# Written-out even and odd half steps for the attention of a four-layer token block, with the softmax scalings moved into the half that makes them

## The chip, the cores and the metric

One NeuronCore of a Trainium2 chip runs the whole kernel as one program. The metric is the device time of one execution in microseconds (us). TensorE multiplies, ScalarE (ACT), VectorE (DVE) and GpSimd (POOL) compute elementwise, SyncE (SP) only issues DMAs. Every engine works off its own instruction stream in order and waits on semaphores for the others.

## The reference, cut to what matters

Four layers are added to `x` (8 batches x 128 tokens x 512): a linear layer with gated low-rank adapters, a gated MLP with adapters, a linear layer with one weight per batch, and grouped-query attention over a paged cache. The change touches the attention alone:

```python
q = _rope(_rmsnorm(einsum('bsd,ed->bse', x, Wq)), pos)      # 32 query heads of 128
k = _rope(_rmsnorm(einsum('bsd,ed->bse', x, Wk)), pos)      # 8 key heads
v = einsum('bsd,ed->bse', x, Wv)
scores = einsum('bqhd,bkhd->bhqk', q, concat(k_cache, k)) * SCALE   # 512 cached + 128 new keys
probs = softmax(where(valid, scores, -1e30))
o = einsum('bhqk,bkhd->bqhd', probs, concat(v_cache, v))
x = x + o.reshape(b, s, 4096) @ Wo.T
```

## The kernel before, in words

All large products are split in two: a float32 factor is written as a rounded high part (made by ACT) and a low part, the difference (made by DVE, for the caches by POOL), and three matmuls replace one (high x high, high x low, low x high).

The attention is 32 **steps** `n` (4 blocks of two key heads x 8 batches), each of two **half steps**, one per key head with its four query heads: even (`s` = 0, group `i` = 2n) and odd (`s` = 1, group 2n+1). In half `i` the four engines work on three groups at once:

- group `i`: the scaled probabilities are transposed in five key tiles (`turn_probs`, PE L883), copied as high part by ACT (`high_probs` L1181) and low part by DVE (`low_probs` L1577), and weighed with the values (`weigh`, PE L898 to L901, three matmuls a tile). ACT and DVE take the sum (`high_o` L1213, `low_o` L1582), and PE multiplies it with Wo in the next half (`project_out`, 12 matmuls, lines L686 to L688), which waits for `o_taken`.
- group `i+1`: for four heads PE makes scores (`score` L866 to L871: three matmuls of 512 columns and one float32 product with the new keys, which the hardware runs as two of 128 columns), DVE masks them and takes the maximum (`mask_scores` L1566), ACT takes the exponential and its sum (`exp_scores` L1175), DVE inverts the sum (`invert_sum` L1571) and POOL scales (`scale_probs` L550). There are two score slots in PSUM, so a score waits for the exponential of two heads earlier.
- group `i+2`: PE projects the queries (`project_q`, 12 matmuls), ACT copies them (`take_raw_q` L1154), POOL and DVE rotate them (`sine_q` L544, `cosine_q` L1547, `sum_q` L1554 and L1555), PE transposes them (`turn_q` L855), and ACT and DVE take them out (`take_q` L1168 and L1169, `low_q` L1519). Even halves also rotate and transpose the new keys (`turn_k` L844, `take_k` L1163), odd halves project keys and values of step n+2 (`project_kv`, 12 matmuls; `take_kv` L1145 and L1147, `low_vn` L1513).

Transposed probabilities alternate between two PSUM banks `PT[0]` and `PT[1]`, and the transposed queries use `PT[1]` too, so `turn_q` waits until DVE has made the low part of tile 3. Queries, rotated keys and Wo products share a third bank `PJ`.

Cached keys and values come by SP: `load_step(m)` loads the rotation table and then, in `load_cache`, 32 DMAs of 32 KB (16 pages each of keys L425 and values L429). It starts when POOL has made the last low values from the buffer (`low_v` L562, waited for at L293). ACT rounds what came (`high_k` L1187, `high_v` L1192), POOL makes the low parts (`low_k` L557, `low_v`).

The order is written by hand: on every engine one function `half` is called twice a step. Steps 0 and 1, the last two, and the four around each of the three changes of block (phase -2 to 1: the last two steps of a block and the first two of the next) are unrolled, the others run in loops of two steps (`over_steps`). In these four, POOL loads the next block's weights (`next_weights` L334) and ACT and DVE split them in 20 pieces (`split_piece`, DVE L1467) at places that the table `SPLITS` gives, four to a half.

In `half` of the kernel before, POOL scales heads 0 to 2 of group `i+1` and starts with head 3 of the group that PE turns in this half; DVE takes the inverse for that head in the same way:

```python
scale_probs(j - 1, 1 - s, REP - 1)      # POOL, first work of a half
invert_sum(i, s, REP - 1)               # DVE, second work of a half
```

Of the kernel before, what the change touches and what calls it, by code (L numbers as in the profile page):

```python
# [45 lines left out]
def build(nc, a, out, x3_dram, turn_dram):  # L46
# [178 lines left out]
    with ExitStack() as ctx:  # L225
# [52 lines left out]
        q_cosine = sem("q_cosine")  # L278
# [61 lines left out]
        def more(n, ahead):  # L340
# [134 lines left out]
        def _(pool):  # L475
# [106 lines left out]
            for h in range(REP - 1):  # L582
                scale_probs(0, 0, h)
# [8 lines left out]
            def half(j, s, v, k, phase, blk):  # L592

                next_weights(phase, s, 0, blk)
                scale_probs(j - 1, 1 - s, REP - 1)
                if v is None:
                    return
                if k and s == 1:
                    rstd_k(k[0])
                low_v(*v)  # L600
                scale_probs(j, s, 0)
                next_weights(phase, s, 1, blk)
                if k:
                    sine_q(*k)
                    low_k(*k)
                scale_probs(j, s, 1)
                if k:
                    rstd_q(k[0], k[2])
                next_weights(phase, s, 2, blk)
                scale_probs(j, s, 2)  # L610

            def step(n, par, phase, k):
                last = not more(n, 1)
                m, j = n + 1, 2 * n + 1
                if more(n, 2):
                    load_tokens(n + 2, par)
                half(j, 1, (n, par, 1), (m, 1 - par, 0) if not last else None, phase, k)
                half(j + 1, 0, (m, 1 - par, 0) if not last else None, (m, 1 - par, 1) if not last else None, phase, k)
# [5 lines left out]
        def _(pe):  # L624
# [222 lines left out]
            def turn_q(m, s):  # L847
# [4 lines left out]
                elif s == 1:  # L852
                    pe.wait_ge(q_low, 1)
                for h in range(REP):
# [3 lines left out]
            def score(j, m, par, s, h):  # L858
# [10 lines left out]
                if h == 0 and s == 0:  # L869
                    pe.wait_ge(k_taken, m + 1)  # L870
# [3 lines left out]
            def turn_probs(i, s, t):  # L874
                if t == 1:
                    pe.wait_ge(q_low, min(i + 2, GROUPS) if isinstance(i, int) else i + 2)
# [48 lines left out]
            def half(i, n, par, s, scores, queries, out_rows, keys=None):  # L925

# [798 lines left out]
```

## Time and profile before

| | |
|---|---|
| median of three runs | 1559.12 us (1555.98 to 1559.24) |
| the profiled execution's own time | 1556.83 us |
| its span | 1555.1 us, 31398 instructions |
| busy: PE, PE weight load | 1448.4 us (93%), 1164.5 us (75%) |
| busy: DVE, ACT, POOL | 1035.2 (67%), 848.1 (55%), 615.2 us (40%) |
| mean granted TensorE clock | 0.986 |
| DMA | 112.43 MB, 72 GB/s |

The attention fills the span from about 400 us on. A matmul's busy time in this profile is longer than the time from its start to the next one's, since matmuls are pipelined: what PE loses is read from starts and from the idle time in brackets, not from busy shares. In a timeline a row gives start, duration, engine, line and operation, then written tensor <- read tensors, the count, and in brackets idle time before it and who ended it.

### The profile page before, as it was taken

Reading aid. Unit: us, or ns where it says so; the run is one execution under the profiler, and the core shown is the slowest. Engines: PE = TensorE matmul, PEld = TensorE weight load, DVE = VectorE, ACT = ScalarE, POOL = GpSimd, SP = SyncE. Lnnn points to the kernel's source line nnn. Section 1 sums busy time; section 2 is a strip of 40 time slices with the busy share of each in tenths; the row PEclk is TensorE's granted clock in tenths of the full one; section 3 lists DMA queues with packets and bytes.
Section 4 is the critical chain, followed back from the end, with each engine's and each line's share of the span. In section 5 each row is a group of like instructions: output and inputs, shape, how many; then the busy total and the mean of one; then the engine's idle time right before and its main releaser. Section 6 shows DMA issues by size and latency. Waiting matters only on the chain.

```text
span 1555.1 us, 31398 instructions
## 1 busy us (share of the span) xinstructions
PE 1448.4 (93%) x7328; PEld 1164.5 (75%) x7328; DVE 1035.2 (67%) x2072; ACT 848.1 (55%) x2167; POOL 615.2 (40%) x794
## 2 busy tenths in 40 slices
PE   6999998995799999999999989999999999999997
PEld 4467776994688888777788877778887777788885
DVE  4367786664576666777666667676666777666664
ACT  1111122343666666667666657676665767666663
POOL 1000000001455545554555455455455555555451
PEclk9999998997999999999999999999999999999999
DMA  9211112444122222322221132322222332122101
GB/s 221 67 47 38 40 41 77 154 149 138 49 49 52 52 66 76 105 79 75 53 52 51 51 106 75 104 50 53 64 54 77 102 83 71 52 52 52 51 10 54
DMA packets 128339, 112.43 MB, mean 72 GB/s; under 512 B 86946, under 2 KB 108451, under 8 KB 125523
## 3 DMA queue, kind: packets, MB, share of 16 engines
q1 hardware_dynamic: 115490, 73.03, 17.7%
q0 software_dynamic: 7408, 31.63, 6.4%
q10 hardware_dynamic: 5312, 6.29, 1.1%
q8 instruction: 52, 0.85, 0.2%
q14 instruction: 77, 0.62, 0.1%
HBM read 102.49 MB, written 8.39 MB: 71 GB/s over the span
## 4 chain that ended last, share of the span: by engine, by line
PE 69%; issue 8%; DVE 8%; POOL 7%; ACT 5%; DVEq 1%; DMA 1%; ACTq 1%; POOLq 0%
PE ps L686 12%; PE ps L688 12%; PE ps L687 11%; POOL part_s L544 5%; PE ps L883 5%; PE ps L738 4%; DVE pt_l L1577 3%; PE ps L901 3%; PE ps L701 2%; PE ps L898 2%; PE ps L899 2%; PE ps L868 2%; PE ps L866 2%; PE ps L871 2%; PE ps L867 2%
## 5 line engine op out<-in xcount | busy, mean ns | idle before, releaser
L550 POOL TENSOR_SCALAR prob<-prob,rden 128x640 f32<-128x640 f32 x256 | 205.7, 803 | 250.9 <-DVE rden L1571 250.9
L1175 ACT ACTIVATE prob<-ps,negmax 128x640 f32<-128x640 f32 x256 | 204.6, 799 | 181.4 <-DVE negmax L1566 181.0
L1577 DVE TENSOR_TENSOR pt_l<-ps,pt_h 128x512 fp32r<-128x512 f32 x320 | 215.3, 685 | 56.8 <-ACT pt_h L1181 56.7
L1566 DVE CUSTOM_DVE_ANT_0 ps<-ps,mask,rs_q 128x640 f32<-128x640 f32 x256 | 222.3, 887 | 12.7 <-issue 6.4
L1181 ACT CAST pt_h<-ps 128x512 fp32r<-128x512 f32 x320 | 175.4, 582 | 66.5 <-PE ps L883 66.5
L883 PE MATMUL ps<-ident,prob 128*128 128x128 f32 x1280 | 182.6, 273 | 5.8 <-POOL prob L550 5.8
L544 POOL TENSOR_TENSOR part_s<-q_raw,turn 128x512 f32<-128x512 f32 x64 | 83.3, 1302 | 261.6 <-ACT q_raw L1154 261.6
L883 PEld LDWEIGHTS ps<-ident,prob 128*128 128x128 f32 x1280 | 155.8, 140 | 39.7 <-POOL prob L550 6.5
L686 PE MATMUL ps<-w_h,x_hl 128*128 128x512 f32 x384 | 164.4, 428 | 6.3 <-DVE w_l L1467 3.5
L688 PE MATMUL ps<-w_h,x_hl 128*128 128x512 f32 x384 | 152.8, 398 | 0.0
L687 PE MATMUL ps<-w_l,x_hl 128*128 128x512 f32 x384 | 152.1, 396 | 0.0
L557 POOL TENSOR_TENSOR k_l<-kc,k_h 128x512 fp32r<-128x512 f32 x64 | 82.1, 1283 | 150.2 <-ACT k_h L1187 150.2
L866 PE MATMUL ps<-k_h,q_h 128*128 128x512 f32 x256 | 119.5, 467 | 4.5 <-ACT prob L1175 2.6
L871 PEld LDWEIGHTS ps<-k_new,q_t 128*128 128x128 f32 x512 | 96.3, 190 | 30.6 <-ACT k_new L1163 8.9
L898 PE MATMUL ps<-pt_h,v_h 128*128 128x512 f32 x256 | 111.5, 436 | 0.0
L686 PE MATMUL ps<-w_h,o_h 128*128 128x512 f32 x256 | 105.8, 413 | 4.4 <-DVE o_l L1582 3.2
L901 PE MATMUL ps<-pt_l,v_h 128*128 128x512 f32 x256 | 102.8, 402 | 1.4 <-DVE pt_l L1577 1.4
L871 PE MATMUL ps<-k_new,q_t 128*128 128x128 f32 x512 | 99.7, 276 | 4.6 <-ACT k_new L1163 4.6
L868 PE MATMUL ps<-k_h,q_l 128*128 128x512 f32 x256 | 101.6, 397 | 0.0
L867 PE MATMUL ps<-k_l,q_h 128*128 128x512 f32 x256 | 100.9, 394 | 0.0
L688 PE MATMUL ps<-w_h,o_l 128*128 128x512 f32 x256 | 100.4, 392 | 0.0
L687 PE MATMUL ps<-w_l,o_h 128*128 128x512 f32 x256 | 100.0, 391 | 0.0
(223 smaller groups left out, 3299.0 us busy)
## 6 DMA issues: line engine op xcount, KB each, us to landing
kc<-in_k_cache SPq DMA_DIRECT2D x512, 32.0 KB, 1.8
vc<-in_v_cache SPq DMA_DIRECT2D x512, 32.0 KB, 1.7
x_hl<-x_scratch POOLq DMA_DIRECT2D x30, 512.0 KB, 4.0
w_raw<-in_w SPq DMA_DIRECT2D x8, 1024.0 KB, 4.9
turn<-turn_scratch SPq DMA_DIRECT2D x32, 256.0 KB, 3.4
w_raw<-in_wq POOLq DMA_DIRECT2D x6, 1024.0 KB, 5.7
w_raw<-in_wo POOLq DMA_DIRECT2D x6, 1024.0 KB, 5.6
w_gu<-in_w_gu SPq DMA_DIRECT2D x11, 512.0 KB, 3.4
```

Source lines behind the costliest of these rows:

```text
L544: pool.tensor_tensor(part_s[:], q_raw[:], turn[par][:, 1:2, :].to_broadcast([P, REP, DH]), ALU.mult).then_inc(q_sine, 1)
L550: pool.tensor_scalar(prob[s][:, h], prob[s][:, h], rden[:, s, h:h + 1], 1.0, ALU.mult, ALU.mult).then_inc(prob_ready, 1)
L686: pe.matmul(to, ah, bh, start=pairs[1] and n == 0, stop=False)
L687: pe.matmul(to, ah, bl, start=False, stop=False)
L688: mm = pe.matmul(to, al, bh, start=False, stop=pairs[2] and n == len(pairs[0]) - 1)
L866: pe.matmul(to, q_h[s][:, h], k_h[s][:].rearrange("p j t -> p (j t)"), start=True, stop=False)
L871: pe.matmul(s_ps[:, slot, CACHED:KEYS], q_t[s][:, h], k_new[par][:, s], start=True, stop=True).then_inc(scored, 1)
L883: mm = pe.transpose(ps[:, PT[t % 2], h * T:(h + 1) * T], prob[s][:, h, c:c + P], ident[:])
L1175: act_e.activation(prob[s][:, h], s_ps[:, h % 2, 0:KEYS], ACT.Exp, bias=negmax[:, s, h:h + 1], scale=-1.0, accum_out=den[:, s, h:h + 1]).t ...
L1181: act_e.copy(pt_h[(s + t) % 2][:], ps[:, PT[t % 2]]).then_inc(pt_high, 1)
L1566: dve.tensor_tensor_reduce(x, x, mask[par][:], rs_q[:, s, h:h + 1], 3.4e38, ALU.add, ALU.min, negmax[:, s, h:h + 1]).then_inc(masked, 1)
L1577: dve.tensor_tensor(pt_l[x][:], ps[:, PT[t % 2]], pt_h[x][:].bitcast(F32), ALU.subtract).then_inc(pt_low, 1)
```

## The change

`half` is replaced by `half_even` and `half_odd` on POOL, PE, ACT and DVE, each with its own order. All four scalings of a group, and all four inverses, now stand in the half that makes the scores. On PE two scores stand ahead of the first two turns of the probabilities; `project_out` is third in even halves and first in odd ones; `turn_q` comes last but one. `take_kv` is cut into `take_v`, `take_raw_k` and `square_k`, `take_q` into `take_q` and `copy_q`, DVE's `rotate_k` into `turn_k_parts` and `sum_k`. Nobody waits for the new semaphore `q_high`; DVE's `low_q` waits for `q_taken` as before, and PE now also waits for `q_taken`. The token load of POOL moves from the start of a step to the end of its even half. The 20 weight pieces are spread otherwise. No arithmetic is added or left out. Of the diff, the table, PE, and the even halves of ACT and DVE (without the lines of the old `half`, which is printed above):

```diff
         SPLITS = {
-            (-2, 0): ((), (), ((W_KV, 0),), ((W_KV, 1),)),
-            (-2, 1): (((W_KV, 2),), ((W_KV, 3),), ((W_Q[0], 0), (W_Q[0], 1)), ((W_Q[0], 2), (W_Q[0], 3))),
-            (-1, 0): ((), ((W_Q[1], 0),), ((W_Q[1], 1),), ((W_Q[1], 2), (W_Q[1], 3))),
-            (0, 0): tuple(((W_O[0], c),) for c in range(KD)),
-            (0, 1): ((), ((W_O[1], 0),), ((W_O[1], 1),), ((W_O[1], 2), (W_O[1], 3))),
+            (-2, 0): ((), (), ((W_KV, 0),), ((W_KV, 1), (W_KV, 2))),
+            (-2, 1): (((W_KV, 3),), ((W_Q[0], 0),), ((W_Q[0], 1), (W_Q[0], 2)), ((W_Q[0], 3),)),
+            (-1, 0): tuple(((W_Q[1], c),) for c in range(KD)),
+            (0, 0): (((W_O[0], 0), (W_O[0], 1)), ((W_O[0], 2),), ((W_O[0], 3),), ()),
+            (0, 1): (((W_O[1], 0), (W_O[1], 1)), ((W_O[1], 2),), ((W_O[1], 3),), ()),
         }
...
+                    pe.wait_ge(q_taken, j + 1)
+                    if s == 0:
+                        pe.wait_ge(k_taken, m + 1)
...
+                    queries = min(i + 2, GROUPS) if isinstance(i, int) else i + 2
+                    pe.wait_ge(q_low, queries)
+                    pe.wait_ge(q_taken, queries)
...
+            def half_even(i, n, par, scores, queries, out_rows):
                 if scores:
                     score(*scores, 0)
+                    score(*scores, 1)
+                turn_probs(i, 0, 0)
+                turn_probs(i, 0, 1)
                 if out_rows:
                     project_out(*out_rows)
-                turn_probs(i, s, 0)
-                turn_probs(i, s, 1)
-                if scores:
-                    score(*scores, 1)
+                weigh(i, n, par, 0, 0)
+                turn_probs(i, 0, 2)
+                weigh(i, n, par, 0, 1)
                 if queries:
                     project_q(*queries, 0, 2)
-                weigh(i, n, par, s, 0)
-                turn_probs(i, s, 2)
+                turn_probs(i, 0, 3)
                 if queries:
                     project_q(*queries, 2, KD)
-                weigh(i, n, par, s, 1)
-                turn_probs(i, s, 3)
-                weigh(i, n, par, s, 2)
-                turn_probs(i, s, 4)
+                weigh(i, n, par, 0, 2)
+                turn_probs(i, 0, 4)
                 if scores:
                     score(*scores, 2)
+                weigh(i, n, par, 0, 3)
+                weigh(i, n, par, 0, 4)
                 if queries:
-                    turn_q(queries[0], s)
-                weigh(i, n, par, s, 3)
-                weigh(i, n, par, s, 4)
-                if queries and s == 0:
                     turn_k(queries[0])
+                    turn_q(queries[0], 0)
+                if scores:
+                    score(*scores, 3)
+            def half_odd(i, n, par, scores, queries, out_rows, keys):
+                if out_rows:
+                    project_out(*out_rows)
+                if scores:
+                    score(*scores, 0)
+                    score(*scores, 1)
+                turn_probs(i, 1, 0)
+                turn_probs(i, 1, 1)
+                if queries:
+                    project_q(*queries, 0, 2)
+                weigh(i, n, par, 1, 0)
+                turn_probs(i, 1, 2)
+                if queries:
+                    project_q(*queries, 2, KD)
+                weigh(i, n, par, 1, 1)
+                turn_probs(i, 1, 3)
+                if scores:
+                    score(*scores, 2)
+                weigh(i, n, par, 1, 2)
+                turn_probs(i, 1, 4)
+                if scores:
+                    score(*scores, 3)
+                weigh(i, n, par, 1, 3)
+                if queries:
+                    turn_q(queries[0], 1)
+                weigh(i, n, par, 1, 4)
                 if keys:
                     project_kv(*keys)
-                if scores:
-                    score(*scores, 3)
...
-                act_e.copy(q_h[s][:], ps[:, PT[1]])
+                act_e.copy(q_h[s][:], ps[:, PT[1]]).then_inc(q_high, 1)
+            def copy_q(m, s):
+                act_e.wait_ge(q_turned, 2 * m + s + 1)
+                wait(act_e, scored, 8 * m + 4 * s - 4)
                 act_e.copy(q_t[s][:], ps[:, PT[1]]).then_inc(q_taken, 1)
...
+            def half_even(i, v, k, phase, blk):
+                high_probs(i, 0, 0)
+                high_probs(i, 0, 1)
+                if k:
+                    high_k(*k)
                 if v:
                     high_v(*v)
+                    exp_scores(i + 1, 1, 0)
+                for u, c in splits(phase, 0)[0]:
+                    split_piece(u, c, blk)
                 if v:
+                    exp_scores(i + 1, 1, 1)
+                high_probs(i, 0, 2)
+                for u, c in splits(phase, 0)[1]:
                     split_piece(u, c, blk)
+                high_probs(i, 0, 3)
+                if k:
+                    take_raw_q(k[0], 0)
+                high_probs(i, 0, 4)
+                for u, c in splits(phase, 0)[2]:
                     split_piece(u, c, blk)
                 if k:
+                    square_q(k[0], 0)
+                high_o(i)
+                if k:
+                    take_k(k[0], k[1])
+                    take_q(k[0], 0)
+                for u, c in splits(phase, 0)[3]:
+                    split_piece(u, c, blk)
+                if k:
+                    copy_q(k[0], 0)
+                if v:
+                    exp_scores(i + 1, 1, 2)
+                    exp_scores(i + 1, 1, 3)
+            def half_odd(i, v, k, phase, blk, keys):
...
+            def half_even(i, scores, queries, out_rows, phase, blk):
+                low_probs(i, 0, 0)
+                low_probs(i, 0, 1)
                 if scores:
                     mask_scores(*scores, 0)
                 if out_rows:
                     add_out(*out_rows)
                 if scores:
                     mask_scores(*scores, 1)
+                if queries:
+                    turn_k_parts(queries[0], queries[1])
+                if scores:
+                    invert_sum(i + 1, 1, 0)
+                if queries:
+                    sum_k(queries[0])
+                low_probs(i, 0, 2)
+                for u, c in splits(phase, 0)[0]:
+                    split_piece(u, c, blk)
+                for u, c in splits(phase, 0)[1]:
+                    split_piece(u, c, blk)
+                low_probs(i, 0, 3)
+                if queries:
                     set_mask(queries[0], queries[1])
                 if scores:
+                    invert_sum(i + 1, 1, 1)
                 if queries:
                     cosine_q(*queries)
+                low_probs(i, 0, 4)
+                if queries:
+                    sum_q(queries[0], 0)
+                if scores:
+                    mask_scores(*scores, 2)
+                low_o(i)
+                for u, c in splits(phase, 0)[2]:
                     split_piece(u, c, blk)
+                if scores:
+                    mask_scores(*scores, 3)
+                if queries:
+                    low_q(queries[0], 0)
+                if scores:
+                    invert_sum(i + 1, 1, 2)
+                for u, c in splits(phase, 0)[3]:
+                    split_piece(u, c, blk)
+                if scores:
+                    invert_sum(i + 1, 1, 3)
+            def half_odd(i, scores, queries, out_rows, phase, blk, keys):
```

**PE, end of the even half, in the loop of steps** (`q_h`, `q_l`: queries of the group being scored; `q_rot`: those of the next; `prob_97`: scaled probabilities of group i; `pt_h`, `pt_l`: their transposed parts). Before:

```order
L883 MATMUL ps<-ident,prob_97 128x128 x4
L288 REGISTER_ALU
L866 MATMUL ps<-k_h_127,q_h_119 128x512
L867 MATMUL ps<-k_l_129,q_h_119 128x512
L868 MATMUL ps<-k_h_127,q_l_121 128x512
L871 MATMUL ps<-k_new_103,q_t_102 128x128
L848 REGISTER_ALU
L851 ISA
L855 MATMUL ps<-ident,q_rot 128x128 x4
L897 REGISTER_ALU
L898 MATMUL ps<-pt_h_109,v_h_130 128x512
```

Now, from the same score on:

```order
L896 MATMUL ps<-k_new_103,q_t_102 128x128
...
L925 MATMUL ps<-pt_h_109,v_h_130 128x512
L926 MATMUL ps<-pt_h_109,v_l_132 128x512
L928 MATMUL ps<-pt_l_111,v_h_130 128x512
...
L925 MATMUL ps<-pt_h_108,v_h_130 128x512
L926 MATMUL ps<-pt_h_108,v_l_132 128x512
L928 MATMUL ps<-pt_l_110,v_h_130 128x512
...
L866 MATMUL ps<-ident,k_rot 128x128 x2
L873 ISA
L878 MATMUL ps<-ident,q_rot 128x128 x4
```

The turn of the queries has moved behind the products of tiles 3 and 4 and behind the turn of the keys.

**POOL, even half, in the loop** (`prob_98`: group i+1; `prob_97`: group i). Before:

```order
L569 DMA x_hl_105<-x_scratch 128x1024
L548 ISA
L550 TENSOR_SCALAR prob_97<-prob_97,rden 128x640
L516 ISA
L288 REGISTER_ALU
L519 TENSOR_SCALAR ms<-ss_k 128x2
L520 ISA
L521 TENSOR_TENSOR rs_k<-ms,neghalf 128x2
L560 REGISTER_ALU
L288 REGISTER_ALU
L562 TENSOR_TENSOR v_l_133<-vc_59,v_h_131 128x512
```

Now, at the end of the even half:

```order
L535 TENSOR_SCALAR rs_q<-ms 128x4
L548 REGISTER_ALU
L550 TENSOR_SCALAR prob_98<-prob_98,rden 128x640
L548 REGISTER_ALU
L550 TENSOR_SCALAR prob_98<-prob_98,rden 128x640
L288 ISA
L569 DMA x_hl_105<-x_scratch 128x1024
```

The last scaling of a group has left the head of the next half, and the token load has gone behind it.

**DVE, end of the even half, in the loop.** Before:

```order
L1577 TENSOR_TENSOR pt_l_110<-ps,pt_h_108 128x512
L1543 ISA
L1547 TENSOR_TENSOR ps<-ps,turn_117 128x512
L1554 TENSOR_TENSOR q_rot<-ps,part_s 128x4x64
L1555 TENSOR_TENSOR q_rot<-ps,part_s 128x4x64
L1574 REGISTER_ALU
L1577 TENSOR_TENSOR pt_l_111<-ps,pt_h_109 128x512
L1574 REGISTER_ALU
L1577 TENSOR_TENSOR pt_l_110<-ps,pt_h_108 128x512
```

Now:

```order
L1685 TENSOR_TENSOR pt_l_110<-ps,pt_h_108 128x512
L1682 REGISTER_ALU
L1685 TENSOR_TENSOR pt_l_111<-ps,pt_h_109 128x512
L1611 ISA
L1611 TENSOR_SCALAR mask_78<-iota,len_f 128x512
L1679 RECIPROCAL rden<-den 128x1
L1651 ISA
L1655 TENSOR_TENSOR ps<-ps,turn_117 128x512
L1682 REGISTER_ALU
L1685 TENSOR_TENSOR pt_l_110<-ps,pt_h_108 128x512
L1662 TENSOR_TENSOR q_rot<-ps,part_s 128x4x64
L1663 TENSOR_TENSOR q_rot<-ps,part_s 128x4x64
```

The low parts of tiles 3 and 4 no longer stand behind the rotated queries' sum, which is now last.

## Rows read from the trace of the kernel before

**Rows 1.** Windows: length, busy PE, PEld, DVE, ACT, POOL, clock; steady step, block changes

```profile
563.46:598.53 35.07, 33.98 (x183) 28.32 (x182) 23.61 (x55) 22.55 (x61) 18.30 (x23) 1.00 0.21 52
...
598.53:745.70 147.17, 139.14 (x722) 113.14 (x721) 107.36 (x237) 100.66 (x264) 78.65 (x97) 1.00 0.30 87
885.90:1037.70 151.80, 141.36 (x724) 114.54 (x722) 107.52 (x237) 100.55 (x264) 78.63 (x97) 0.99 0.30 85
1177.90:1327.90 150.00, 139.65 (x723) 113.22 (x721) 107.27 (x237) 100.65 (x264) 78.62 (x97) 1.00 0.30 85
```

**Rows 2.** Waits of PE from 400 to 1540 us: total, times, longest

```profile
PE ps L855 <- DVE pt_l L1577: 36.2, 62, 1.0
PE ps L883 <- POOL prob L550: 5.8, 3, 2.2
PE ps L871 <- ACT k_new L1163: 4.6, 10, 0.8
```

**Rows 3.** Timeline of PE: the turn of the queries in an odd and an even half

```profile
574.73 0.40 PE L868 MATMUL ps<-k_h,q_l 128*128 128x512 f32 x1
574.97 0.39 PE L871 MATMUL ps<-k_new,q_t 128*128 128x128 f32 x2
575.84 0.66 PE L855 MATMUL ps<-ident,q_rot 128*128 128x128 f32 x4 [0.48 <-DVE pt_l L1577]
576.25 0.48 PE L898 MATMUL ps<-pt_h,v_h 128*128 128x512 f32 x1
...
593.67 0.39 PE L871 MATMUL ps<-k_new,q_t 128*128 128x128 f32 x2
594.67 0.55 PE L855 MATMUL ps<-ident,q_rot 128*128 128x128 f32 x3 [0.61 <-DVE pt_l L1577]
```

**Rows 4.** Timelines of ACT, POOL and DVE in that even half: the query chain

```profile
590.92 0.59 ACT L1154 COPY q_raw<-ps 128x512 f32<-128x512 f32 x1 [0.29 <-PE ps L688]
591.85 1.28 POOL L544 TENSOR_TENSOR part_s<-q_raw,turn 128x512 f32<-128x512 f32 x1 [3.69 <-ACT q_raw L1154]
593.61 0.41 DVE L1555 TENSOR_TENSOR q_rot<-ps,part_s 128x256 f32<-128x256 f32 x1
593.94 1.28 DVE L1577 TENSOR_TENSOR pt_l<-ps,pt_h 128x512 fp32r<-128x512 f32 x2
```

**Rows 5.** Timeline of ACT and DVE: taking the sum out

```profile
780.02 0.69 DVE L1582 TENSOR_TENSOR o_l<-ps,o_h 128x512 fp32r<-128x512 f32 x1 [0.31 <-ACT o_h L1213]
...
597.11 0.60 ACT L1213 CAST o_h<-ps 128x512 fp32r<-128x512 f32 x1
```

**Rows 6.** The page's costliest groups: total, mean ns, idle before

```profile
L550 POOL TENSOR_SCALAR prob<-prob,rden 128x640 f32<-128x640 f32 x256 | 205.7, 803 | 250.9 <-DVE rden L1571 250.9
L1175 ACT ACTIVATE prob<-ps,negmax 128x640 f32<-128x640 f32 x256 | 204.6, 799 | 181.4 <-DVE negmax L1566 181.0
```

**Rows 7.** Timelines at a block's first step: DVE, POOL

```profile
908.62 0.89 DVE L1566 CUSTOM_DVE_ANT_0 ps<-ps,mask,rs_q 128x640 f32<-128x640 f32 x1 [3.21 <-issue]
...
909.81 0.80 POOL L550 TENSOR_SCALAR prob<-prob,rden 128x640 f32<-128x640 f32 x1 [3.77 <-DVE rden L1571]
```

**Rows 8.** Timelines of POOL and SP, and the page's DMA part: one cache load

```profile
803.42 1.28 POOL L562 TENSOR_TENSOR v_l<-vc,v_h 128x512 fp32r<-128x512 f32 x1
...
805.77 0.33 SPq L425 DMA_DIRECT2D kc<-in_k_cache  x1
...
832.54 0.37 SPq L429 DMA_DIRECT2D vc<-in_v_cache  x1
...
vc<-in_v_cache SPq DMA_DIRECT2D x512, 32.0 KB, 1.7
```

**Rows 9.** Timelines of DVE and POOL: weight splits, alone and beside a scaling

```profile
643.74 0.68 DVE L1467 TENSOR_TENSOR w_l<-w_raw,w_h 128x512 fp32r<-128x512 f32 x1
667.33 1.15 DVE L1467 TENSOR_TENSOR w_l<-w_raw,w_h 128x512 fp32r<-128x512 f32 x1
...
667.13 0.81 POOL L550 TENSOR_SCALAR prob<-prob,rden 128x640 f32<-128x640 f32 x1
```

More of the change, by code:

```diff
@@ L614, in step @@
                 m, j = n + 1, 2 * n + 1
[L615 to L618, printed above, removed]
+                half_even(j, (n, par, 1), (m, 1 - par, 0) if not last else None,
+                          (n + 2, par) if more(n, 2) else None, phase, k)
+                half_odd(j + 1, (m, 1 - par, 0) if not last else None, (m, 1 - par, 1) if not last else None, phase, k)
             over_steps(pool, step)
@@ L1242, in half @@
+                high_probs(i, 1, 4)
+                for u, c in splits(phase, 1)[2]:
+                    split_piece(u, c, blk)
+                if v:
+                    exp_scores(i + 1, 0, 2)
+                if k:
+                    take_q(k[0], 1)
+                    copy_q(k[0], 1)
+                if v:
+                    exp_scores(i + 1, 0, 3)
+                high_o(i)
+                for u, c in splits(phase, 1)[3]:
                     split_piece(u, c, blk)
-                high_o(i)
@@ new lines, in half_even @@
+                if scores:
[5 more added lines that the diff above has]
+                for u, c in splits(phase, 0)[3]:
+                    split_piece(u, c, blk)
+                if scores:
+                    invert_sum(i + 1, 1, 3)
+            def half_odd(i, scores, queries, out_rows, phase, blk, keys):
+                if out_rows:
+                    add_out(*out_rows)
+                if scores:
+                    mask_scores(*scores, 0)
+                low_probs(i, 1, 0)
+                if scores:
+                    mask_scores(*scores, 1)
+                    invert_sum(i + 1, 0, 0)
+                low_probs(i, 1, 1)
+                for u, c in splits(phase, 1)[0]:
+                    split_piece(u, c, blk)
+                low_probs(i, 1, 2)
+                if queries:
+                    cosine_q(*queries)
+                low_probs(i, 1, 3)
@@ L1640, in half @@
                 if queries:
-                    low_q(queries[0], s)
-                for u, c in splits(phase, s)[3]:
+                    sum_q(queries[0], 1)
+                for u, c in splits(phase, 1)[1]:
                     split_piece(u, c, blk)
+                low_probs(i, 1, 4)
                 if scores:
-                    invert_sum(i + 1, 1 - s, 2)
+                    invert_sum(i + 1, 0, 1)
+                    invert_sum(i + 1, 0, 2)
+                    mask_scores(*scores, 3)
+                for u, c in splits(phase, 1)[2]:
+                    split_piece(u, c, blk)
+                if queries:
+                    low_q(queries[0], 1)
+                if scores:
+                    invert_sum(i + 1, 0, 3)
                 low_o(i)
@@ L1648, in half @@
                     low_vn(*keys)
-                if scores:
-                    mask_scores(*scores, 3)
+                for u, c in splits(phase, 1)[3]:
+                    split_piece(u, c, blk)
             def step(n, par, phase, k):
```

161 lines of the change are left out of this document (86 added, 75 removed).

## The prediction

> **What bounds the kernel now.** I read the windows first, stage by stage. The work before the attention is not touched; it counts only as a constant. In the attention PE is busy 33.98 of the 35.07 us of a steady step, DVE 23.61, ACT 22.55 and POOL 18.30 [rows 1]. So PE sets the time, and only what PE waits for can be won. The windows also show where it waits more: the three stretches of four steps around a change of block take 147.17, 151.80 and 150.00 us [rows 1], 448.97 in all, and twelve steady steps are 420.84, so these stretches lose 28.1 us beyond what every step loses.
>
> The list of PE's waits says what each step loses: 62 times, so once in every half that turns queries, the turn waits for DVE's low part of tile 3, 36.2 us in total. Then come 5.8 us before the turn of the probabilities (POOL's last scaling) and 4.6 us for the new keys [rows 2]. The timeline gives the true price of the first. Starts of 512-column matmuls are 0.23 us apart (574.73, then 574.97), and each 128-column one takes 0.11, so after the pair of 574.97 the turn could start at 575.19; it starts at 575.84, 0.65 late. In the even half it could start at 593.89 and starts at 594.67, 0.78 late [rows 3]. That is 1.43 us a step, and each restart loses some 0.06 more: 1.55. PE's own work is therefore 35.07 - 1.55 = 33.5 us a step.
>
> The wait is a matter of order, not of load. ACT copies the queries at 590.92, POOL's sine part ends at 593.13, DVE's sum of both parts at 594.02, and only then come the low parts of tiles 3 and 4, the first of which PE waits for [rows 4].
>
> **The change, part by part.** I laid the new order out by hand for one steady step: PE's places from 0.23 us a matmul and 0.11 a small one (a score 0.91, four turns 0.44, a tile's products 0.69, a projection 2.76), the others behind it with the durations of the rows.
>
> *Turn of the queries, even half.* Between the end of the query projection and the turn of keys and queries PE now has three tiles' products, four turns and a score: 2.07 + 0.44 + 0.91 = 3.42 us. The chain copy, sine, sum took 594.02 - 590.92 = 3.10 us, and starts about 0.27 after PE's last matmul, 3.37. The low part of tile 4 stands ahead of the sum on DVE and may push it by 0.1. So the 0.78 shrinks to between 0 and 0.1. The low part of tile 3 is made some 3 us earlier than PE needs the bank.
>
> *Odd half.* There PE has three tiles' products, eight turns and two scores in between, 2.07 + 0.88 + 1.82 = 4.77 us, against 3.37 and a mask (0.89, [rows 7]), 4.3. The 0.65 goes to zero.
>
> *Product with Wo.* In the odd half it now comes first. From the end of the even half's last products PE has 0.22 + 0.44 + 0.91 = 1.57 us of work; ACT's copy 0.60 and DVE's low part 0.69 [rows 5] with some 0.35 of hand-over make 1.64. A new wait of 0.1.
>
> *Scalings one half early.* A turn of group i+1 needs the mask 0.89, the exponential 0.80, an inverse and POOL's scaling 0.80 of head 3 [rows 6, 7], some 3.4 us with the hand-overs. In the odd half PE covers it with the product with Wo and two scores, 4.6 us; ACT holds the third exponential back behind the copies of the queries, which costs 0.5 of the difference. In the even half the last score is three pieces and 3.45 us of work earlier, then two scores more. Nothing there. In a steady step this part gains nothing either: PE did not wait for the scaling except three times [rows 2]. Its cover is the two scores put ahead of the turns; without them 1.8 us a half would be gone and PE would wait about 0.5 there.
>
> *What is late next.* PE waits now also for `q_taken`, but ACT gives it ahead of the `q_low` that stands beside it: nothing. The splitting of ACT's and DVE's functions moves no work. Rating the new waits at 0.2 us a step (bounds 0 and 0.7, the upper if each of the three hand-overs is 0.2 longer than read), a step takes 33.7 to 33.8 us, 1.3 less, and 31 steps gain **40 us** (bounds 25 and 48).
>
> *Changes of block, 28.1 us.* At the second and third block DVE stands still for 3.21 us for nothing but its own instructions, and POOL's last scaling, held by DVE, comes 3.77 us late [rows 7]; PE loses up to 2.2 [rows 2]. I expect DVE's stop to stay, but now the scalings are done, and PE has two scores, eight turns and the product with Wo (5.5 us) before it needs a low part that DVE has at about 4 us in a steady half: 7.2 with the stop, of which the second tile's slack takes most. Perhaps 0.5 stays of 2. The weight splits before delayed the new keys (4.6 us over ten waits [rows 2]); now the copy of the keys stands ahead of the last splits. But 20 pieces of 0.68 us [rows 9] a block on DVE have to go somewhere: in phase 0 three stand between the low parts of tiles 2 and 3, 2.0 us against 1.5 of room, and five in the odd half of phase -2 push the low queries to the next half's first score. I count 4 us a block as left, 12 of 28: **16 us** gained (bounds 6 and 24).
>
> POOL's moved token load is one DMA a step, issued some 19 us later and needed 11 us after that: nothing, as long as it lands within these 11. Start and end of the attention: the first turn has one more score ahead (-1), the last two halves have no projections to hide behind (+1): 0, within 2.
>
> *Sum.* 1556.8 (the profiled execution's own; the median of the runs is 1559.1, 0.15% higher) - 40 - 16 = **1501 us**.
>
> *A rule against it.* A split beside a scaling took 1.15 us where one alone takes 0.68 [rows 9]. The Trainium skill (SBUF - State Buffer, "Who interferes with whom") says that a VectorE instruction with both inputs in SBUF and a GpSimd instruction that reads SBUF exclude each other for a whole instruction; by that rule, the trace agrees. It turns the spread of splits and the rotated keys, now beside a scaling, into a rival below.
>
> The 3.21 us stop is bound up with leaving a loop. The Trainium skill (Runtime: NRT & Kernel Launch, "Instruction fetch mechanics") says that a taken branch whose target is not in the loaded pages waits for a fetch; by it the stops stay, since the change keeps the loops.
>
> **The rivals.**
>
> *Part of the waits comes back* (0.17). Three new places have slack between -0.1 and +0.5 us. For: all are worked out from single rows, and all in one half hang on the query chain. Against: the chain consists of fixed durations, and no wait stands inside it but its own hand-overs. If each half keeps 0.35 us, 31 steps gain 22 and the blocks 10: 1525 us.
>
> *VectorE and POOL shut each other out* (0.07). A collision costs 0.47 (1.15 - 0.68). For: 60 pieces and six rotated-key instructions a step now stand nearer to scalings. Against: before the low part of tile 2 DVE has over 1 us of room. If all 60 pieces pay on PE's path, 28 us; the blocks gain nothing and 12 are lost: 1529 us.
>
> *The cache load becomes the bound: slower* (0.04). The low values end at 804.70, SP begins at 805.77, issues until 832.54, and the last lands 1.7 us later [rows 8]: 29.5 us. ACT now rounds keys and values one behind the other early in the even half, ahead of the exponential, and POOL makes the low values again: 0.6 + 0.6 + 1.3 + 0.2 more, a ring of 32.2 us, where PE needs 33.7. In the order before, the keys were rounded behind tile 2, after POOL's low values, so the ring had more room. It decides from a load of 28.3 us on; this one took 26.8. If loads took 30.5 us, steps would last 35.9: 31 x 0.8 more, and the blocks gain 10: 1572 us. Against: nothing in the rows is that slow.
>
> *The block changes lose nothing any more* (0.05): 1501 - 12 = 1489 us.
>
> *The change doesn't do what it says*: the early copy of the high queries frees nobody, for `low_q` still waits for both copies. That is in the sum.
>
> **How the numbers follow.** Forecast 0.67, its own range 1490 to 1513. With 0.17 for waits that return and most of the rivals around them, the range is 1487 to 1527; outside lie half of the 1489 case, half of the contention case, the ring, and the tails. Runs of this kernel differ by about 0.2%, which is what a measurement can tell from no change. Only the ring, and a mishap like it, is slower: 0.04. The same within 0.2%: 0.01. Faster: 0.95.
>
> **What would show it.** Right: the wait of the query turn for the low part falls from 36.2 us to under 8; a steady step is 33.5 to 34.0 us; the turn's releaser becomes the sum of the queries, and the product with Wo waits some 0.1 for the low sum; the wait for POOL's scaling at block changes is below 1 us while DVE's 3 us stop stays. Wrong: a steady step above 34.4 us, a wait of ACT for a cache load, or over 8 us lost at a block change.

## The result and the profile after

| | before | after |
|---|---|---|
| median | 1557.55 us (1554.39 to 1559.24) | 1496.99 us (1493.94 to 1499.42) |
| profiled execution | 1556.83 us | 1494.56 us |
| its span | 1555.1 us | 1492.9 us |

Both medians are of four runs; that of the kernel before has one run more than the 1559.12 us above. The ratio is 0.9612, with a 95% interval of 0.9583 to 0.9642: faster by 61 us. The time lies 4 us below the forecast of 1501.

The windows of the changed kernel, one steady step and the three stretches of four steps around a change of block, have the columns of [rows 1]:

```profile
554.63:588.26 33.63, 33.63 (x182) 28.33 (x180) 23.59 (x54) 22.27 (x62) 18.39 (x24) 1.00 0.21 55
588.26:725.20 136.94, 135.86 (x722) 113.05 (x720) 105.91 (x236) 99.15 (x266) 79.49 (x98) 1.00 0.32 93
859.80:997.46 137.66, 136.23 (x722) 112.85 (x720) 106.67 (x236) 99.16 (x265) 79.47 (x98) 1.00 0.32 93
1132.03:1269.50 137.47, 136.03 (x722) 112.88 (x720) 106.49 (x236) 99.33 (x266) 79.50 (x98) 1.00 0.32 93
```

A step takes 33.63 us and PE is busy in all of it; before it took 35.07. 31 steps give 31 x 1.44 = 44.6 us. The three stretches last 412.07 us, 8.5 beyond twelve steady steps, where 28.1 were lost: 19.6 us. Together that is 64.2, and the spans differ by 62.2; by subtraction the missing 2.0 us lie at the start and the end of the attention. The other engines do what they did (DVE 23.59 against 23.61 us a step): waits went, and no work.

PE's waits from 400 to 1490 us (total, times, longest) answer to [rows 2]:

```profile
PE ps L928 <- DVE pt_l L1685: 3.7, 5, 1.2
PE ps L708 <- DVE o_l L1690: 1.9, 2, 1.4
PE ps L889 <- DVE q_l L1625: 1.9, 4, 1.2
PE ps L925 <- ACT pt_h L1242: 1.4, 3, 0.8
PE ps L889 <- ACT prob L1236: 1.1, 1, 1.1
PE ps L708 <- DVE w_l L1573: 0.8, 4, 0.2
PE ps L866 <- DVE q_rot L1663: 0.7, 4, 0.2
```

None occurs 62 times, or 31. The wait of the query turn, 36.2 us, is gone, and so is that for the scaling. The end of an even half shows how, in PE's timeline:

```profile
789.32 0.39 PE L896 MATMUL ps<-k_new,q_t 128*128 128x128 f32 x2
789.46 0.47 PE L925 MATMUL ps<-pt_h,v_h 128*128 128x512 f32 x1
...
790.70 0.40 PE L928 MATMUL ps<-pt_l,v_h 128*128 128x512 f32 x1
790.93 0.38 PE L866 MATMUL ps<-ident,k_rot 128*128 128x128 f32 x2
791.15 0.60 PE L878 MATMUL ps<-ident,q_rot 128*128 128x128 f32 x4
...
792.50 0.50 PE L708 MATMUL ps<-w_h,o_h 128*128 128x512 f32 x1
```

and in ACT's and DVE's timelines of the same half:

```profile
787.69 0.59 ACT L1211 COPY q_raw<-ps 128x512 f32<-128x512 f32 x1 [0.80 <-PE ps L710]
791.13 0.59 ACT L1280 CAST o_h<-ps 128x512 fp32r<-128x512 f32 x1 [0.55 <-PE ps L928]
...
790.39 0.41 DVE L1663 TENSOR_TENSOR q_rot<-ps,part_s 128x256 f32<-128x256 f32 x1
791.75 0.69 DVE L1690 TENSOR_TENSOR o_l<-ps,o_h 128x512 fp32r<-128x512 f32 x1
```

The query chain runs from 787.69 to 790.80, 3.11 us as in [rows 4] (3.10), and the turn starts at 791.15, 0.35 after it. The low sum ends at 792.44, and the product with Wo starts 0.06 later. Neither has brackets: PE waits for neither.

### The profile page after: what moved, and what is told of

It is laid out like the page before. It is cut to its first block and busy times, and to the rows that moved or that the text cites. A ratio compares the mean times of both kernels' runs of the same rounds, so it can differ in the third digit from the quotient of the medians.

```text
span 1492.9 us, 31588 instructions
## 1 busy us (share of the span) xinstructions
PE 1432.6 (96%) x7328; PEld 1162.8 (78%) x7328; DVE 1030.6 (69%) x2072; ACT 838.7 (56%) x2167; POOL 620.4 (42%) x794
## 5 line engine op out<-in xcount | busy, mean ns | idle before, releaser
L550 POOL TENSOR_SCALAR prob<-prob,rden 128x640 f32<-128x640 f32 x256 | 212.3, 835 | 243.6 <-DVE rden L1679 243.4
L1242 ACT CAST pt_h<-ps 128x512 fp32r<-128x512 f32 x320 | 184.5, 588 | 221.9 <-PE ps L910 221.0
L1674 DVE CUSTOM_DVE_ANT_0 ps<-ps,mask,rs_q 128x640 f32<-128x640 f32 x256 | 226.6, 886 | 20.4 <-PE ps L896 17.8
L708 PE MATMUL ps<-w_h,x_hl 128*128 128x512 f32 x384 | 160.6, 418 | 6.3 <-DVE w_l L1573 3.5
L710 PE MATMUL ps<-w_h,x_hl 128*128 128x512 f32 x384 | 152.5, 397 | 0.0
L889 PE MATMUL ps<-k_h,q_h 128*128 128x512 f32 x256 | 117.1, 457 | 4.8 <-ACT prob L1236 2.3
L926 PE MATMUL ps<-pt_h,v_l 128*128 128x512 f32 x256 | 100.4, 392 | 0.0
```

The source lines that it names most:

```text
L550: pool.tensor_scalar(prob[s][:, h], prob[s][:, h], rden[:, s, h:h + 1], 1.0, ALU.mult, ALU.mult).then_inc(prob_ready, 1)
L708: pe.matmul(to, ah, bh, start=pairs[1] and n == 0, stop=False)
L710: mm = pe.matmul(to, al, bh, start=False, stop=pairs[2] and n == len(pairs[0]) - 1)
L889: pe.matmul(to, q_h[s][:, h], k_h[s][:].rearrange("p j t -> p (j t)"), start=True, stop=False)
L1242: act_e.copy(pt_h[(s + t) % 2][:], ps[:, PT[t % 2]]).then_inc(pt_high, 1)
L1674: dve.tensor_tensor_reduce(x, x, mask[par][:], rs_q[:, s, h:h + 1], 3.4e38, ALU.add, ALU.min, negmax[:, s, h:h + 1]).then_inc(masked, 1)
```

## The experiments

Steady steps are read from the start of the product with Wo to the next one of the same half, as above. A half is named by the product that opens the stretch: "even" runs from the product in the even half to the one in the odd half (12.89 us in a steady step), "odd" from there to the next even one (20.75 us). Excess at a block is what the four steps around its change take beyond four steady ones. Ratios are to the kernel before; those of the changed kernel are 0.9612, and 0.9616 in a repeat beside the last pair of experiments.

### Undoing one part of the new order

**The turn of the queries back behind the third score.** This gives up the cover of two tiles' products.

```diff
                     score(*scores, 2)
+                if queries:
+                    turn_q(queries[0], 0)
                 weigh(i, n, par, 0, 3)
...
                     turn_k(queries[0])
-                    turn_q(queries[0], 0)
```

> The changed kernel with one edit on PE: in the even half the turn of the queries stands right behind the third score again (as before), ahead of the products of tiles 3 and 4. Theory (the place of the turn is what won the time): in the trace of the changed kernel the third score ends at 789.5 and the rotated queries are ready at 790.8, so PE waits 1.3 us in each even half: 31 x 1.3 = 40 us, about 1537 us, waits for q_rot and not for pt_l. Rival (the earlier low parts on DVE alone freed the turn, PE's place is free): within 5 us of 1497.

Measured: 1560.76 us, ratio 1.0037 [1.0019, 1.0055], a step of 35.58 us, against the 1537 us expected. Both of PE's waits in its timeline:

```profile
776.54 0.39 PE L896 MATMUL ps<-k_new,q_t 128*128 128x128 f32 x2
778.25 0.65 PE L878 MATMUL ps<-ident,q_rot 128*128 128x128 f32 x4 [1.33 <-DVE q_rot L1664]
...
781.03 0.39 PE L896 MATMUL ps<-k_new,q_t 128*128 128x128 f32 x2
781.68 0.50 PE L708 MATMUL ps<-w_h,o_h 128*128 128x512 f32 x1 [0.26 <-DVE o_l L1691]
```

From start to start 1.71 us pass where two small matmuls need 0.22: 1.49 lost. Ahead of the product with Wo 0.65 us pass for the same 0.22: 0.43 lost, more than the 0.26 in brackets. Together that is 1.92 of the 1.95 us that the step lost. The second wait comes from the same move, as ACT's and DVE's timelines show:

```profile
780.32 0.59 ACT L1281 CAST o_h<-ps 128x512 fp32r<-128x512 f32 x1 [2.52 <-PE ps L928]
```

```profile
780.93 0.69 DVE L1691 TENSOR_TENSOR o_l<-ps,o_h 128x512 fp32r<-128x512 f32 x1 [2.06 <-ACT o_h L1281]
```

Both stood idle for PE's products. The four matmuls of the turn now stand ahead of these products and no longer behind them, where they covered the copy and the low sum. So the place of this turn is worth more than the whole gain, and I had priced it too low: it paid for a second wait.

**DVE's sum of the queries ahead of the low parts of tiles 3 and 4, as before.** PE's order stays new.

```diff
-                low_probs(i, 0, 3)
...
                     cosine_q(*queries)
-                low_probs(i, 0, 4)
-                if queries:
                     sum_q(queries[0], 0)
+                low_probs(i, 0, 3)
+                low_probs(i, 0, 4)
```

> The changed kernel with one edit on DVE: in the even half the cosine and the sum of the queries stand ahead of the low parts of tiles 3 and 4 again. Theory (the low parts behind the query chain are the other half of the old wait): low part 3 would end at about 791.4 where PE needs it at 789.9, so 1.5 us a step, 46 us, about 1543 us, the wait now at the products of tile 3. Rival (only PE's order matters, since the turn now comes late): within 5 us of 1497.

Measured: 1543.12 us, ratio 0.9914 [0.9884, 0.9944], a step of 35.17 us. PE's timeline:

```profile
770.12 0.40 PE L926 MATMUL ps<-pt_h,v_l 128*128 128x512 f32 x1
771.80 0.50 PE L928 MATMUL ps<-pt_l,v_h 128*128 128x512 f32 x1 [1.28 <-DVE pt_l L1685]
```

The size came out as expected. The low part stands behind the sum, the sum behind POOL's sine part, and PE meets the low part at the next product instead of at the turn. The move on PE alone would only have changed the place of the wait.

Both edits touch the even half. That the turn of the odd half, 0.65 us of the old loss, no longer waits is read from the list of PE's waits; no run undoes it alone.

**The last scaling and inverse back at the head of the next half.**

```diff
             def half_even(j, v, k, x, phase, blk):
+                scale_probs(j - 1, 0, 3)
...
-                    scale_probs(j, 1, 3)
```

(the odd half and DVE's `invert_sum` alike)

> The changed kernel with the last head's inverse (DVE) and scaling (POOL) put back at the start of the next half. Theory: in the even half POOL then does it behind the low values and the query norms, ready at about 813.6 where the fourth transposition of the first turn stands at 812.8: 0.85 us a step, 26 us, about 1523 us; nothing in odd halves. Rival (the prediction's sentence that this part gains nothing in a steady step): 1497 to 1501 us, with 2 us a block change lost.

Measured: 1544.36 us, ratio 0.9913 [0.9883, 0.9942], 21 us more than the 1523 of my theory. Steady steps take 34.65 and 35.1 us by turns, 34.88 on average, so 1.25 more than in the changed kernel; the first of the four unrolled steps at the second and the third change of block takes 39.9 and 39.8 instead of 34.4 and 34.2, and the three stretches lose 19.6 us against 8.5. The timelines of POOL and PE give the cause:

```profile
755.49 0.19 POOL L530 TENSOR_SCALAR ms<-ss_q 128x4 f32<-128x4 f32 x1 [1.43 <-ACT junk L1192]
755.77 1.04 POOL L532 TENSOR_TENSOR ms<-ms,neghalf 128x4 f32<-128x4 f32 x1
...
757.39 0.80 POOL L550 TENSOR_SCALAR prob<-prob,rden 128x640 f32<-128x640 f32 x1 [0.19 <-issue]
...
758.25 0.77 PE L910 MATMUL ps<-ident,prob 128*128 128x128 f32 x5 [1.02 <-POOL prob L550]
```

At the end of an odd half POOL makes the norms of the queries, which wait 1.43 us for ACT's squares; ACT's new order puts these last. A scaling behind them starts at 757.39, and PE, after two scores, is at its turns. In the changed kernel the scaling stands ahead of the norms. So the early scaling is what allows the squares to be late, and what takes 11 us off the block changes. About 3.4 of these 11 are the clock: two waits of 3.96 and 3.77 us for the scaling are each followed by 3.4 us at a granted clock of 0.50.

**The first score of the odd half ahead of the product with Wo.**

```diff
+                if scores:
+                    score(*scores, 0)
                 if out_rows:
                     project_out(*out_rows)
                 if scores:
-                    score(*scores, 0)
```

> The changed kernel with one edit on PE: in the odd half the first score stands ahead of the product with Wo, as before. Theory (the late turn of the queries is paid for by the product with Wo put ahead of the scores): the odd half's first score would start at 792.5 and DVE ends the low queries at 794.4, so PE waits 1.9 us in each odd half, 31 x 1.9 = 58 us, about 1555 us, the wait named q_l. Rival (two scores ahead of the turns, not the place of the product, are the cover): within 5 us of 1497.

Measured: 1586.27 us, ratio 1.0207 [1.0179, 1.0235], 31 us more than expected. PE waits for the low queries as foreseen (`PE ps L889 <- DVE q_l L1626`, 59.5 us over 35 times), and where the granted clock is 1.00 a step takes 35.5 us, the expected 33.63 + 1.9. The rest is the clock, here in PE's timeline and the windows (columns of [rows 1]):

```profile
532.27 0.64 PE L889 MATMUL ps<-k_h,q_h 128*128 128x512 f32 x1 [1.82 <-DVE q_l L1626]
532.71 0.63 PE L890 MATMUL ps<-k_l,q_h 128*128 128x512 f32 x1
533.13 0.63 PE L891 MATMUL ps<-k_h,q_l 128*128 128x512 f32 x1
```

```profile
475.00:510.50 35.50, 33.67 (x182) 28.22 (x181) 23.29 (x55) 22.19 (x62) 18.42 (x23) 1.00 0.20 54
...
532.50:535.90 3.40, 3.40 (x10) 2.73 (x10) 0.17 (x1) 0.02 (x1) 2.07 (x3) 0.50 0.28 59
```

After the wait of 1.82 us the granted clock is 0.50 for 3.4 us, the 1.2 GHz level, and matmul starts are 0.42 to 0.43 us apart instead of 0.23. I counted 20 such stretches behind 425 us, 72.6 us in all, against 2 with 10.6 us in the kernel before and 2 with 10.8 us in the changed one. A stretch at half the clock loses half its length, and half of the 61.8 us more is 31, the missing amount.

### One part alone, in the kernel before

**Only the turn of the queries late** (behind tile 4's products), and **only the scalings and inverses early**:

```diff
-                if queries:
-                    turn_q(queries[0], s)
                 weigh(i, n, par, s, 3)
                 weigh(i, n, par, s, 4)
+                if queries:
+                    turn_q(queries[0], s)
```

> The kernel before with one edit on PE: the turn of the queries behind the products of tiles 3 and 4 in both halves. Theory (the orders belong together): the wait for pt_l, 36.2 us, goes, but the low queries now come 1.0 us after the next half's first score wants them and the sum's low part later too, so an odd half loses 1.0 to 1.5 us: 1550 to 1565 us. Rival (moving the turn on PE is enough): 31 x 1.4 less, about 1514 us.

```diff
-                scale_probs(j - 1, 1 - s, REP - 1)
...
                 scale_probs(j, s, 2)
+                scale_probs(j, s, 3)
```

(DVE's `invert_sum` for head 3 moves likewise to the end of the half)

> The kernel before with only the scalings (and inverses) of the fourth head moved one half early. Theory: a steady step gains nothing, and DVE's inverse now waits for the exponential ahead of the next mask, up to 0.3 us a step lost; 4 to 6 us gained at the two block changes with the 3.2 us stop: 1551 to 1565 us. Rival (the early scaling is the main gain): 1530 us or less.

Measured: 1589.25 us, ratio 1.0218 [1.0198, 1.0237], step 35.64; and 1585.4 us, ratio 1.0193 [1.0174, 1.0212], step 36.14. PE's waits from 400 to 1560 us, first with the late turn, then with the early scaling:

```profile
PE ps L866 <- DVE q_l L1519: 26.0, 28, 0.9
PE ps L901 <- DVE pt_l L1577: 17.7, 35, 1.2
```

```profile
PE ps L855 <- DVE pt_l L1577: 39.6, 62, 2.0
PE ps L686 <- DVE acc L1589: 14.4, 29, 2.7
```

With the late turn its wait is gone, but the low queries come too late for the next half's first score and DVE's low parts, still behind the sum, for their products. With the early scaling alone the old wait stays (39.6 us) and a new one joins it: the last inverse, now at the end of a half, holds DVE until ACT's exponential is done (DVE's wait of that kind grew from 47.1 to 109.6 us), and PE then waits for DVE to have added up the Wo product. I had expected 1550 to 1565 us for the one and 1551 to 1565 for the other, so both came out over 20 us slower than expected: of the late turn I had named the wait for the low queries and not that for the low parts (17.7 us), of the early scaling I had put the inverse at up to 0.3 us a step, where the step lost 1.07. Two parts that alone make the kernel slower by 34 and 30 us belong to a change that gains 61.

### The splits of the weights

**The old table in the new order**, only the five rows of `SPLITS`:

> The changed kernel with the old table of weight splits. The four steps at each change of block now lose 2.4, 3.2 and 3.0 us over steady ones. Theory (the new halves, not the new table, won the 19 us): the loss stays within 8 to 15 us in all, 1494 to 1503 us; the even half of phase 0, which now lasts 14.42 us for 12.89, gets shorter because its first two pieces no longer stand together. Rival (the table won it): 20 us or more lost, 1509 us or more.

Measured: 1507.72 us, ratio 0.9676 [0.9640, 0.9713]; steady step 33.60; excess at the blocks 22.0 us against 8.5. PE's timeline in phase 0:

```profile
691.44 0.38 PE L896 MATMUL ps<-k_new,q_t 128*128 128x128 f32 x2
694.32 0.50 PE L708 MATMUL ps<-w_h,o_h 128*128 128x512 f32 x1 [2.50 <-DVE w_l L1573]
```

The same place with the new table:

```profile
688.70 0.50 PE L928 MATMUL ps<-pt_l,v_h 128*128 128x512 f32 x1 [0.51 <-DVE pt_l L1685]
689.37 0.44 PE L866 MATMUL ps<-ident,k_rot 128*128 128x128 f32 x2 [0.17 <-DVE q_rot L1663]
...
691.37 0.50 PE L708 MATMUL ps<-w_h,o_h 128*128 128x512 f32 x1 [0.21 <-DVE w_l L1573]
```

The odd half of phase 0 now begins with the new block's Wo, and the old table makes its last piece at the end of the even half. So with the new order and the old table only 6.1 of the 19.6 us at the blocks are won, and 13.5 hang on the table. Of the 13.5, about 5 are the clock: each of the three waits of 2.5 us is followed by 3.4 us at a granted clock of 0.50. The expectation of 8 to 15 us of loss is refuted. The 22.0 us are what the rival said (20 or more), and the time is 1 us short of its 1509.

**Two of these pieces a half earlier.** In the later blocks, two pieces of `W_O[0]` go to the odd half of phase -1:

```diff
+            later = {(-1, 1): ((), (), ((W_O[0], 0),), ((W_O[0], 1),)), (0, 0): ((), ((W_O[0], 2),), ((W_O[0], 3),), ())}
```

> The changed kernel with another place for two of W_O[0]'s pieces at the later three blocks: they go to the odd half of phase -1 (third and fourth place), so that only one of the remaining two stands between DVE's low parts of tiles 2 and 3 in the even half of phase 0. Theory (those three pieces make that half 14.42 us long instead of 12.89): the half returns to 12.9 to 13.1, 3 x 1.4 = 4 us less, about 1493 us. Rival (the odd half of phase -1 now loses as much): no change against the changed kernel run beside it.

> The changed kernel once more, unedited, beside the run above on the same chip: 1494 to 1500 us.

Measured: 1497.36 and, for the changed kernel again, 1497.46 us. The even half of phase 0 fell from 14.42 to 13.48 us, and the odd half of phase -1 rose from 20.75 to between 21.3 and 21.7. Against the 1493 us expected nothing was gained, as the rival said: in these two places the pieces cost about the same.

### The cache load

**Six of the sixteen page numbers are read twice on SP**, in the changed kernel and in the one before. Output and transfers are unchanged.

```diff
                     page = sp.value_load(ids[0:1, ds(2 * NB + b * NPAGE + j, 1)], min_val=0, max_val=63)
+                    if j % 3 == 0:
+                        page = sp.value_load(ids[0:1, ds(2 * NB + b * NPAGE + j, 1)], min_val=0, max_val=63)
```

> The changed kernel with six page numbers of each cache load read twice by SP, which stretches the 26.6 to 28.4 us of issuing to some 30 to 33 us; no other engine does more. Theory (the ring low values, load, high keys, high values, low values has a period of load + 5.4 us, so its margin is 1 to 2 us): a step of load + 5.4 where that is over 33.6, for a load of 31.5 us 36.9 us and about 1595 us, ACT waiting for the keys' DMA. Rival (the load is hidden anyway): within 5 us of 1497.

> The same edit on the kernel before. Theory: there the keys are rounded 2.7 us after the low values of the same half, so the load has 35.1 + 2.7 - 1.1 - 1.7 = 35 us: a load of 30 to 33 us changes nothing, within 5 us of the kernel before. Rival (any longer load costs time in both): slower by the same as the changed kernel.

Measured: the changed kernel 1559.63 us, ratio 1.0033 [1.0016, 1.0049]; the one before 1554.42 us, ratio 1.0001 [0.9983, 1.0018]. Loads take 29.6 to 31.9 us in both, some 3 more. ACT's timeline in the changed kernel, slowed:

```profile
770.66 0.62 ACT L1250 CAST k_h<-kc 128x512 fp32r<-128x512 f32 x1 [4.23 <-DMA kc<-in_k_cache]
771.19 0.62 ACT L1255 CAST v_h<-vc 128x512 fp32r<-128x512 f32 x1
```

The same edit costs 62 us in the new order and nothing in the old: the mechanism of the slower rival is there. Steady steps vary from 33.6 to 37.4 us and average 35.1, near the 30.0 + 5.4 = 35.4 us of the ring (low values, load, rounding, low values again) for the median load; 36 of the 62 us fall in the three stretches around block changes. Part of the 62 is the clock: in the attention five stretches of 3.4 or 6.8 us, 23.9 in all, ran at a granted clock of 0.50, which is 12 us at most. I had expected 1595 from loads of 31.5 us; their median was 30.0. Unslowed, the ring's end in the changed kernel reads (SP, then ACT):

```profile
784.16 0.33 SPq L425 DMA_DIRECT2D kc<-in_k_cache  x1
...
810.99 0.37 SPq L429 DMA_DIRECT2D vc<-in_v_cache  x1
```

```profile
814.13 0.63 ACT L1248 CAST k_h<-kc 128x512 fp32r<-128x512 f32 x1
```

With 1.7 us to land [rows 8] the cache is there at 812.7, and ACT rounds it at 814.13: 1.4 us of room.

That is the room of one load. Issuing took from 26.6 to 28.4 us in the changed kernel, and behind the late or long loads nothing was left. ACT waited three times for cached keys, 1.3 us in all, here behind the longest load:

```profile
1222.70 0.62 ACT L1248 CAST k_h<-kc 128x512 fp32r<-128x512 f32 x1 [0.38 <-DMA kc<-in_k_cache]
```

In the kernel before there is no such wait in the attention.

## Why the prediction was right, and where not

**The bound and the steady step: right, the term too small.** The wait of the query turn was the loss, and it was a matter of order. The forecast was 1.3 us a step and 40 us, the chip gave 1.44 and 44.6. The step that failed is "rating the new waits at 0.2 us a step": there are none. The forecast's 33.5 us for PE's own work was itself 0.1 too small (33.63 without a wait), so the step missed by 0.1 and not by 0.2. For the turn of the even half I had counted 3.42 us of PE work and left out the turn of the keys, which stands ahead of it (0.22); the slack is 0.35 where 3.42 - 3.37 gave 0.05 at best. For the product with Wo PE's work came out at the forecast 1.57 (790.93 to 792.50), but the hand-overs were 0.35 in my sum and only 0.20 before ACT in the timeline, so 1.51 stand against 1.57. The expected signs "the turn's releaser becomes the sum of the queries" and "the product with Wo waits some 0.1" did not appear. A slip without effect: between the odd half's last score and its end I counted 3.45 us of PE work, but tile 3's products and the turn of the queries stand there too, so it is 4.58.

**Scalings one half early: a step that failed.** I wrote that this part gains nothing in a steady step, its cover being the two scores ahead of the turns. It was read from the old order. Within the new one it is worth 1.25 us a step, nearly the whole gain, since ACT's squares and POOL's norms moved behind it; alone in the old order it costs 1.07 (36.14 - 35.07). In neither does it stand at nothing, and no row of before could show it, as the queue that it meets is made by the rest of the change.

**Changes of block: right in size, two causes overlooked.** 16 us forecast, 19.6 measured; the loss left was put at 12 and is 8.5. Two places account for 6.6 of the 8.5: phase 0's even half takes 14.42 us (12.89 in a steady step) and the odd half of phase -2 21.42 (20.75). The first is named in the forecast; for the second it wrote phase -1, though the table has the five pieces in phase -2. The clock was overlooked: in the kernel before, 1.7 of the 28.1 us come from one stretch of 3.4 us at a granted clock of 0.50, behind the longest wait for the scaling:

```profile
910.66 0.77 PE L883 MATMUL ps<-ident,prob 128*128 128x128 f32 x5 [2.17 <-POOL prob L550]
```

The changed kernel has none at its changes of block. The early scalings, to which I credited much of it, are worth 11 us. But I took the table as a redistribution, where 13.5 us hang on it; the two amounts overlap, since 11 and 13.5 are more than 19.6. The old table's harm (Wo needed first in the odd half) follows from the diff, and I did not look for it.

**"DVE's stop stays": not as put.** The stop of [rows 7] lies in the first of the four unrolled steps at a change, phase -2, and not in a block's first step. There the timelines of the changed kernel show POOL's stop, and DVE under another releaser:

```profile
884.41 0.19 POOL L519 TENSOR_SCALAR ms<-ss_k 128x2 f32<-128x2 f32 x1 [3.63 <-issue]
...
882.55 0.69 DVE L1685 TENSOR_TENSOR pt_l<-ps,pt_h 128x512 fp32r<-128x512 f32 x1 [3.21 <-ACT pt_h L1242]
```

DVE's first work is now a low part that waits for ACT, which itself stood 2.50 us where it waits 1.10 in a steady step; DVE stood 3.21 against 1.80. If DVE still stops, it is inside that wait, and the trace can't tell. PE waited for none of the three. The part that mattered, that scores, turns and the product with Wo cover it, is borne out.

**Rivals.** *Waits that come back* and *block changes lose nothing* did not occur. *VectorE and POOL shut each other out* is there and costs nothing that PE's waits show. Twice a part of the rotated key beside the low values took about four times its length, here:

```profile
885.96 1.51 DVE L1636 SCALAR_TENSOR_TENSOR part_ck<-k_raw,rs_k,turn 128x128 f32<-128x128 f32 x1
...
886.01 1.30 POOL L562 TENSOR_TENSOR v_l<-vc,v_h 128x512 fp32r<-128x512 f32 x1
...
887.39 0.34 DVE L1636 SCALAR_TENSOR_TENSOR part_sk<-k_raw,rs_k,turn 128x128 f32<-128x128 f32 x1
```

The Trainium skill (SBUF - State Buffer, "Who interferes with whom") has such pairs exclude each other for a whole instruction. The trace agrees: 1.51 us is POOL's 1.30 and a little. POOL's 256 scalings took 212.3 us in all instead of 205.7. The weight splits, which the rival feared for, collide less than before: 16 of 64 low parts took 1.15 us or more in the kernel before, and in the changed one none over 0.96.

*The cache load*: the ring was taken as load + 5.4, and its chance of 0.04 rested on loads never being slow. One of the signs of being wrong did appear, a wait of ACT for a cache load, three times and 1.3 us in all; the bound it stood for did not, and 3 us more a load would have made it true.

## What to carry to other kernels

Where four in-order engines work on three items at once, price a reordering as one piece: read the chain's durations from the old trace, but lay out the new order of every engine, and for each moved instruction name what stands behind it in its new queue. Parts tried alone can each be slower than either kernel, so they say what the whole hangs on, not what it is worth. When waits are gone, look for the ring with the least room (here a cache load, 1.4 us at one load and none at three) before adding work to any queue.

## What was not expected of the hardware

A regular wait can cost twice. With the score first, PE's wait of 1.82 us was followed by 3.4 us at a granted clock of 0.50; it followed 18 of the 28 waits of this kind, and the stretches cost 31 us beside the 59.5 of the waits. Yet with the sum first or the turn early, PE waited 1.28 and 1.33 us a step and their mean granted clock was 0.989 and 0.986, no lower than the 0.986 of the kernels before and after (0.966 with the score first). Single long waits show the same: in the kernel before the wait of 2.17 us at 910.66 was followed by such a stretch and one of 1.85 us was not; with the old table all three of 2.5 us were, and with the turn early one of three waits of 2.5 us came with one. What sets them apart was not tried.
